# A recommendation tower: sums over d by halves, one s buffer, rows transposed earlier, and ten instead of nine products as three fp32r passes

**Profile.** How to read it: one execution, slowest core, us unless ns; L and a number is a source line. 1 busy time by engine, 2 the same in 40 slices (tenths; PEclk the granted TensorE clock), 3 DMA queues, 4 the chain that set the end, 5 groups by cost and what they waited for, 6 DMA issues and landing times.

```text
span 1583.7 us, 13928 instructions
## 1 busy us (share of the span) xinstructions
PE 1468.9 (93%) x4320; PEld 804.6 (51%) x4320; DVE 1430.1 (90%) x707; ACT 394.1 (25%) x309; POOL 1158.2 (73%) x643
## 2 busy tenths in 40 slices
PE   0069999999999999999999999999999999999999
PEld 0035555555555555555555555555555455555565
DVE  1068999999999999999999999999999999999972
ACT  0012222222222222222212222222212222222244
POOL 7788888888888888888888888888888888100000
PEclk9989999999999999999999999999999999999999
DMA  2588758676787758776787868676777768666300
GB/s 66 112 213 211 174 152 194 164 182 160 200 190 180 190 148 193 171 171 162 198 191 183 186 158 194 162 179 165 186 190 180 190 144 191 161 165 169 80 0 1
DMA packets 112522, 257.54 MB, mean 163 GB/s; under 512 B 19691, under 2 KB 54224, under 8 KB 112485
## 3 DMA queue, kind: packets, MB, share of 16 engines
q1 hardware_dynamic: 92054, 251.84, 63.6%
q0 software_dynamic: 20448, 5.45, 3.7%
HBM read 236.50 MB, written 20.72 MB: 162 GB/s over the span
## 4 chain that ended last, share of the span: by engine, by line
DVE 27%; PE 26%; DMA 20%; issue 15%; SPq 8%; POOL 2%; ACT 1%; DVEq 0%; ACTq 0%; POOLq 0%
DVE unit_ring L701 23%; PE ps L418 17%; DMA x_tiles<-x_rows 11%; DMA x_rows<-x_stage 6%; PE ps L429 5%; SPq L334 3%; SPq L320 3%; DMA y_rows<-l_out 2%; POOL emb L387 2%; SPq L350 2%; DVE low_ring L741 2%; DVE l_out L780 2%; ACT l_out L583 1%; PE ps L492 1%; PE ps L493 0%
## 5 line engine op out<-in xcount | busy, mean ns | idle before, releaser
L387 POOL DMA_INDIRECT emb<-in_tbl,ids_ring x624 | 1148.9, 1841 | 190.2 <-issue 190.2
L418 PE MATMUL ps<-unit_ring,w_sb 128*128 128x512 f32 (+1 forms) x2304 | 1029.5, 598 | 46.5 <-DVE unit_ring L701 43.3
L701 DVE TENSOR_TENSOR unit_ring<-s_tiles,t_tiles 128x2048 f32<-128x2048 f32 x320 | 717.1, 2285 | 12.8 <-PE ps L418 7.8
L418 PEld LDWEIGHTS ps<-unit_ring,w_sb 128*128 128x128 f32 (+1 forms) x2304 | 432.5, 191 | 558.1 <-issue 490.6
L570 ACT ACTIVATE high_ring<-unit_ring 128x2048 fp32r<-128x2048 f32 (+1 forms) x160 | 279.0, 1744 | 869.3 <-DVE unit_ring L701 869.1
L741 DVE TENSOR_TENSOR low_ring<-unit_ring,high_ring 128x2048 fp32r<-128x2048 f32 (+1 forms) x160 | 331.4, 2071 | 2.5 <-ACT high_ring L570 2.5
L701 DVE TENSOR_TENSOR unit_ring<-x_tiles 117x2048 f32<-117x2048 f32 (+1 forms) x128 | 252.9, 2020 | 87.4 <-DMA x_tiles<-x_rows 87.1
L429 PE MATMUL ps<-high_ring,w_high 128*128 128x512 f32 (+1 forms) x576 | 243.2, 503 | 0.0
L429 PE MATMUL ps<-high_ring,w_low 128*128 128x512 f32 (+1 forms) x576 | 179.3, 393 | 0.0
L429 PE MATMUL ps<-low_ring,w_high 128*128 128x512 f32 (+1 forms) x576 | 177.9, 390 | 0.0
L429 PEld LDWEIGHTS ps<-high_ring,w_high 128*128 128x128 f32 (+1 forms) x576 | 109.1, 189 | 86.8 <-issue 76.4
(11 more groups left out here) (40 smaller groups left out, 184.8 us busy)
## 6 DMA issues: line engine op xcount, KB each, us to landing
s_tiles<-x_rows SPq DMA_DIRECT2D x160, 512.0 KB, 16.1
x_tiles<-x_rows SPq DMA_DIRECT2D x160, 468.0 KB
t_tiles<-y_rows SPq DMA_DIRECT2D x128, 512.0 KB, 7.7
emb<-in_tbl,ids_ring POOLq DMA_INDIRECT x624, 7.1
x_rows<-x_stage SPq DMA_DIRECT2D x32, 256.0 KB, 7.9
y_rows<-l_out SPq DMA_DIRECT2D x32, 256.0 KB, 3.0
x_rows<-x_stage SPq DMA_DIRECT2D x16, 128.0 KB, 7.1
x_rows<-x_stage SPq DMA_DIRECT2D x32, 56.0 KB, 7.6
```

Source lines behind the costliest of these rows:

```text
L387: nc.gpsimd.indirect_dma_start(out=emb[i % EMBS][:, f * D:(f + 1) * D], out_offset=None, in_=tables[f], in_offset=bass.IndirectOffsetOnAxi ...
L418: mm = nc.tensor.matmul(acc[:, cols], weights[:, order.index(pair), :], unit_ring[0:rows, slot, n, cols], start=(first and n == 0), stop=( ...
L701: nc.vector.tensor_tensor(out[:, 0:len(unit), :], operand(left, [a for a, _ in unit]), operand(right, [b for _, b in unit]), ALU.mult).the ...
```

**Old kernel.**

- time, median of 3 runs: 1587.52 us (1583.36 to 1589.44)
- the profiled execution: time, span: 1585.52 us, 1583.7 us
- TensorE busy: 1468.9 us, 93%
- VectorE busy: 1430.1 us, 90%
- GpSimd busy: 1158.2 us, 73%; 624 gathers, mean 1841 ns, 0.30 us of issue before each, 7.1 us to landing
- busy from 700 to 900 us: TensorE 197.88, VectorE 198.65, ScalarE 51.44, GpSimd 172.88 us
- reductions over d (L780): 61.1 + 34.1 + 33.9 us busy
- transposes (L410): first start 54.8, then 122.15 and 211.95, last 1370.9 us
- granted TensorE clock: 0.995 of full speed

**Computes.**

```python
def _cin_layer(h, h0, W, b):
    z = jnp.einsum('bhd,bmd->bhmd', h, h0)
    z = z.reshape(z.shape[0], -1, z.shape[-1])
    y = jnp.einsum('oc,bcd->bod', W, z) + b[None, :, None]
    return jax.nn.relu(y)
e = jnp.stack([tbl_0[ids[:, 0]], ..., tbl_38[ids[:, 38]]], axis=1)
y0 = _cin_layer(e, e, W0, b0)                              # 128 outputs
next_hidden, direct0 = (y0[:, :64, :], y0[:, 64:, :])
direct1 = _cin_layer(next_hidden, e, W1, b1)               # 128 outputs
z = jnp.sum(jnp.concatenate([direct0, direct1], axis=1), axis=-1)
h = jnp.concatenate([z, dense_ctx], axis=1)
h = jnp.maximum(h @ W_top1 + b_top1, 0.0)
h = jnp.maximum(h @ W_top2 + b_top2, 0.0)
y = h @ W_top3
```

**Patch.** Seven things, in one diff.

- The sums over d are made by additions of halves: three levels for layer 0 once a tile (both halves of d lie on different partitions of `direct0`), four for layer 1. All seven come between the units of layer 1 of half 0.
- Layer 0's outputs are taken from PSUM in two instructions, `hidden` and `direct0`.
- `s_tiles` has one buffer instead of one for each half, reloaded while layer 1 runs.
- The units of layer 0 change places: (1,4) and (2,4) are now the split ones, (3,4) is plain. Per half-tile 10 of 27 products are split, before 9.
- The transposes of tile i+2 come before layer 1 of half 1 of tile i; before, those of tile i+1 came after layer 0 of half 1. The `emb` buffers stay two, and so do the gathers.
- Staging, writing and loading of x move with them, and SyncE computes its addresses ahead of its waits.
- The weights of the dense layers come into `x_tiles` instead of `s_tiles`.

```diff
-UNITS0 = [[(0, 2), (1, 2)], [(1, 4), (2, 4)], [(3, 4)], [(0, 1), (0, 3)]]
+UNITS0 = [[(0, 2), (1, 2)], [(3, 4)], [(1, 4), (2, 4)], [(0, 1), (0, 3)]]
 SPLIT_AT0, SPLIT_AT1 = (2,), (1, 3, 6, 8)
+LEVELS0, LEVELS1 = 3, 4
...
-        s_tiles = sb("s_tiles", [P, HALVES, RX, COLS])
+        s_tiles = sb("s_tiles", [P, RX, COLS])
...
 # SyncE
+            def tile(i, next_rows):
                 write_y(i + 1, 0)
                 load_t(i + 1, 0)
+                if next_rows:
+                    write_x(i + 2)
                 load_x(i + 1, 1, before(i, L1_ODD).units)
-                load_s(i + 1, 1, before(i, L1_ODD))
+                load_s(i + 1, 0, i, L1_ODD)
                 write_y(i + 1, 1)
                 load_t(i + 1, 1)
+                if next_rows:
+                    load_x(i + 2, 0, before(i + 1, L1_EVEN).units)
+                load_s(i + 1, 1, i + 1, L1_EVEN)
...
 # TensorE
-                pe.wait_ge(l0_evacuated, i * HALVES + 1)
-                layer0(i, L0_ODD)
-                pe.wait_ge(x_staged, i + 1)
-                pe.wait_ge(next_gathered, count)
-                transpose_x(next_rows)
...
+            layer0_odd(0)
+            next_x(1, 1, 16 * F)
+            layer1_even(0)
+            layer0_even(0)
+            next_x(2, 0, 2 * (16 * F))
+            layer1_odd(0)
+            with pe.Fori(0, (TILES - EMBS) // EMBS - 1) as turn:
+                for n in range(EMBS):
+                    i = turn * EMBS + (n + 1)
+                    layer0_odd(i)
+                    layer1_even(i)
+                    layer0_even(i)
+                    next_x(i + 2, (n + 3) % EMBS, (turn + (n + 3) // EMBS + 1) * (16 * F))
+                    layer1_odd(i)
...
 # ScalarE
-                nc.scalar.activation(l0_cols, ps_0[:], ACT.Relu, bias=b0_sb[:]).then_inc(l0_evacuated, 1)
+                nc.scalar.activation(hidden[:], ps_0[0:H1, :], ACT.Relu, bias=b0_sb[0:H1]).then_inc(hidden_ready, 1)
...
+                nc.scalar.activation(direct0[h * H1:(h + 1) * H1, :], ps_0[H1:P, :],
+                                     ACT.Relu, bias=b0_sb[H1:P]).then_inc(l0_evacuated, 1)
...
 # VectorE
-                nc.vector.tensor_reduce(result, rows.rearrange("p d b -> p b d"), AX_X, ALU.add).then_inc(done, 1)
...
+            def sum0(i, level):
+                if level == 0:
+                    dve.wait_ge(l0_evacuated, i * HALVES + 2)
+                else:
+                    dve.wait_ge(sums0, i * LEVELS0 + level)
+                n = COLS >> (level + 1)
+                out = direct0[:, 0:n] if level < LEVELS0 - 1 else direct0_sums[:, bass.ds(i * P, P)]
+                nc.vector.tensor_tensor(out, direct0[:, 0:n], direct0[:, n:2 * n], ALU.add).then_inc(sums0, 1)
...
+            def sum1(i, level):
+                if level == 0:
+                    dve.wait_ge(l1_evacuated, i * HALVES + 3)
+                    pair = direct1
+                else:
+                    dve.wait_ge(sums1, i * LEVELS1 + level)
+                    pair = direct1[:, 0, 0:2 * (COLS >> level)].rearrange("p (a c) -> p a c", a=2)
+                out = pair[:, 0, :] if level < LEVELS1 - 1 else feat_a[:, bass.ds(i * P, P)]
+                nc.vector.tensor_tensor(out, pair[:, 0, :], pair[:, 1, :], ALU.add).then_inc(sums1, 1)
...
-                layer1(i, L1_EVEN, 0, (lambda: reduce1(i - 1, 1), lambda: reduce0(i, 1)))
+                layer1(i, L1_EVEN, 0, sums_of(i - 1, i))
                 layer0(i, L0_EVEN, i + 1, 0)
-                layer1(i, L1_ODD, 1, (lambda: reduce1(i, 0), lambda: reduce0(i + 1, 0)))
+                layer1(i, L1_ODD, 1)
```

More of the change, by code:

```diff
@@ L177, in interaction_kernel @@
         x_stage = sb("x_stage", [P, PIECES, P])
-        x_tiles = sb("x_tiles", [P0, NX, COLS])
-        s_tiles = sb("s_tiles", [P, HALVES, RX, COLS])
+        head_tiles = sb("x_tiles", [P, NX, COLS])
+        x_tiles = head_tiles[0:P0]
+        s_tiles = sb("s_tiles", [P, RX, COLS])
         t_tiles = sb("t_tiles", [P, HALVES, RY, COLS])
@@ L183, in interaction_kernel @@
         low_ring = sb("low_ring", [P, NSPLIT, 2, COLS], F32R)
[L185 to L188, removed]
+        hidden = sb("hidden", [H1, COLS])
+        direct0 = sb("direct0", [P, COLS])
+        direct1 = sb("direct1", [P, HALVES, COLS])
         w0_sb = sb("w0_sb", [P0, len(PLAIN0), OUT])
@@ L199, in interaction_kernel @@
         feat_b = sb("feat_b", [P, B])
+        direct0_sums = sb("direct0_sums", [P, B])
         wt3_sb = sb("wt3_sb", [P, M2])
@@ L208, in interaction_kernel @@
         w0_split_in = w0_split_in.rearrange("p (o n c) -> p o n c", o=2, c=OUT)
-        w1_split_in = l1_cols[:, 0:len(SPLIT1) * OUT]
+        w1_split_in = direct1[:, 0, 0:len(SPLIT1) * OUT]
         w1_split_in = w1_split_in.rearrange("p (n c) -> p n c", c=OUT)
-        wt1_sb = s_tiles[:, 0, 0, :].rearrange("p (a c) -> p a c", c=HID1)
-        wt2_sb = s_tiles[:, 0, 1, :].rearrange("p (a c) -> p a c", c=HID2)
+        wt1_sb = head_tiles[:, 0, :].rearrange("p (a c) -> p a c", c=HID1)
+        wt2_sb = head_tiles[:, 1, :].rearrange("p (a c) -> p a c", c=HID2)
         h1_sb = unit_ring[:, 0].rearrange("p n (q c) -> p (n q) c", c=BANK)
@@ L251, in interaction_kernel @@
         x_loaded = [sem(f"x_loaded{j}") for j in range(NX)]
-        s_loaded = [[sem(f"s_loaded{h}_{k}") for k in range(RX)] for h in range(HALVES)]
+        s_loaded = [sem(f"s_loaded{k}") for k in range(RX)]
         t_loaded = [[sem(f"t_loaded{h}_{j}") for j in range(RY)] for h in range(HALVES)]
@@ L259, in interaction_kernel @@
         splits_used = sem("splits_used")
+        hidden_ready = sem("hidden_ready")
         l0_evacuated = sem("l0_evacuated")
         l1_evacuated = sem("l1_evacuated")
-        reduced0 = sem("reduced0")
-        reduced1 = sem("reduced1")
+        sums0 = sem("sums0")
+        sums1 = sem("sums1")
+        sums0_moved = sem("sums0_moved")
+        feat_b_ready = sem("feat_b_ready")
         head_weights_in = sem("head_weights_in")
@@ L297, in s_view @@
             rows = x_dram[i]
-            return bass.AP(rows.tensor, rows.offset + k * (D * P) + h * COLS,
+            return bass.AP(rows.tensor, rows.offset + (F + k) * (D * P) + h * COLS,
                            [[0, UY], [RX * D * P, VX], [1, COLS]])
@@ L314, in write_x, with to @@
             def write_x(i):
+                def to(line, count, lines=P):
+                    return x_dram[i, line:line + (count - 1) * P + lines].rearrange("(t p) b -> p t b", p=lines)
+                whole = [to(copy * XD, PIECES - 1) for copy in range(2)]
+                last = [to(copy * XD + (PIECES - 1) * P, 1, LAST_PIECE) for copy in range(2)]
+                tail = to(2 * XD, TAIL_PIECES)
                 sp.wait_ge(x_staged, i + 1)
-                def write(line, first, count, lines=P):
-                    to = x_dram[i, line:line + (count - 1) * P + lines].rearrange("(t p) b -> p t b", p=lines)
-                    sp.dma_start(to, x_stage[0:lines, first:first + count, :]).then_inc(x_written, 16)
                 for copy in range(2):
-                    write(copy * XD, 0, PIECES - 1)
-                    write(copy * XD + (PIECES - 1) * P, PIECES - 1, 1, LAST_PIECE)
-                write(2 * XD, 0, TAIL_PIECES)
+                    sp.dma_start(whole[copy], x_stage[:, 0:PIECES - 1, :]).then_inc(x_written, 16)
+                    sp.dma_start(last[copy], x_stage[0:LAST_PIECE, PIECES - 1:PIECES, :]).then_inc(x_written, 16)
+                sp.dma_start(tail, x_stage[:, 0:TAIL_PIECES, :]).then_inc(x_written, 16)
             def load_x(i, h, last_use=None):
                 written = i * (16 * X_WRITES) + 16 * X_WRITES
+                views = [x_view(i, h, j) for j in range(NX)]
                 if last_use is not None:
@@ L333, in load_x, with load_s @@
                 for j in (2, 0, 1, 4, 3):
-                    sp.dma_start(x_tiles[:, j, :], x_view(i, h, j)).then_inc(x_loaded[j], 16)
-            def load_s(i, h, turn=None):
+                    sp.dma_start(x_tiles[:, j, :], views[j]).then_inc(x_loaded[j], 16)
+            def load_s(i, h, done=None, turn=None):
+                views = [s_view(i, h, k) for k in range(RX)]
                 for k in range(RX):
                     if turn is not None:
-                        sp.wait_ge(units_formed, turn.units + 2 * (k + 1))
-                    sp.dma_start(s_tiles[:, h, k, :], s_view(i, h, k)).then_inc(s_loaded[h][k], 16)
+                        sp.wait_ge(units_formed, before(done, turn).units + 2 * (k + 1))
+                    sp.dma_start(s_tiles[:, k, :], views[k]).then_inc(s_loaded[k], 16)
             def write_y(i, h):
-                sp.wait_ge(l0_evacuated, 2 * i + h + 1)
-                sp.dma_start(y_dram[i, h], l0_cols[0:H1, :]).then_inc(y_written[h], 16)
+                to = y_dram[i, h]
+                sp.wait_ge(hidden_ready, 2 * i + h + 1)
+                sp.dma_start(to, hidden[:]).then_inc(y_written[h], 16)
             def load_t(i, h):
```

(135 more changed lines are left out.)

22 lines of the change are left out of this document (6 added, 16 removed).

**Outcome.** Run time went up by 1.8%.

The changed kernel takes 1616.06 us in the median (1611.27 to 1618.11, 4 runs), the kernel before 1585.89 us in the same comparison. The ratio is 1.0185 with a 95% interval of 1.0168 to 1.0202: slower by 1.85%, about 30 us. The profiled execution has a span of 1615.5 us, before 1583.7.

What follows compares the result with a forecast made beforehand. The prediction took the gathers' pace, about 88.2 to 88.5 us a tile, to bound the kernel after a start stall: 197 + 13 x 88.3 = 1345, plus 254, gives span 1599. It predicted 1598 us, range 1577 to 1614.

Steps and rivals of the forecast that it cites:

- The stall: Tile 0, before layer 1's second half: TensorE waits for tile 2's gathers, about 28 us, with nothing to hide it.
- the saving of work: Steady tiles: less TensorE and VectorE work allows 86.5 to 87.5 us a tile instead of 89.1, worth 20 to 30 us.
- the 7 us for landing: Tile 0: tile 2's gathers are done near 190 us and land 7 us later.
- The pace of gathers, about 88.2 to 88.5, sets the tile: Steady tiles after the start: GpSimd's gathers, not TensorE or VectorE, set the tile time, about 88.2 to 88.5 us.
- the last half of tile 13: Near the kernel's end: this half starts at 197 + 13 x 88.3 = 1345 us, and 254 us follow it.
- One split product more: Each half-tile on TensorE: one plain product becomes three passes, saving 0.3 to 0.4 us, 11 us over 32 half-tiles.
- The other side: Steady tiles: gathers slip in between short additions, a tile takes 86.5 us, total about 1577 us; chance of faster 0.16.

**Why the prediction was wrong in its range, and right in its direction.**

The prediction was 1598 us (1577 to 1614), slower; 1616.06 us were measured, just above the range. The main causes of the slowdown are two, each worth 25 us or more by itself: a stall of 26 us in tile 0, where TensorE waits for the gathers of tile 2, and waits for `x_tiles` in every tile, because the loads of x leave late. With the stall taken away alone (only 10 of the 39 gathers of tile 2) the kernel took 1590.54 us; with the writes of the next rows moved behind the loads of x alone, 1588.04 us. Against these two losses, 25 and 28 us, stands the saving of work, some 23 us (1.8 us in each of 13 tiles, read with the writes moved), which leaves about the 30 us that the change cost.

- **The stall** was predicted with 28 us and its mechanism: the transposes of tile 2 now stand ahead of layer 1 of tile 0, and its gathers end near 190 us. Right: the wait was 25.9 us, and GpSimd went over to the next tile at 189.98 us. Only the 7 us for landing were too many: TensorE went on 1.5 us later. The gathers mostly took 1.90 us while VectorE multiplied and 0.94 when it had stopped, as priced. The Trainium skill's page "SBUF — State Buffer", "Who interferes with whom", says that a VectorE instruction with two inputs in SBUF contends with a GpSimd instruction that reads SBUF, and that `tensor_reduce` never contends on this chip. The traces agree with both, as a gather reads its offsets from `ids_ring` in SBUF: in the kernel before, a gather that began during a reduction took 0.94 us, those during multiplications mostly 1.90, some up to 3.04.
- **"The pace of gathers, about 88.2 to 88.5, sets the tile"** is the step that failed. After tile 0 TensorE never waits for a gather in the changed kernel. The ids transfer at the head of tile 3's gathers stands at 189.98 us and that of tile 14's at 1126.3, so 11 tiles of gathers took 936.3 us, 85.1 us each, faster than the tile of 89.8 us. The gathers gained mainly in VectorE's waits, during which they took 0.94 us. With 29 gathers less the later tiles stayed at 89.8 us. But the price was nearly right: with the writes moved, and hardly a wait left, the gathers took 87.2 us a tile, and TensorE, at 87.3, still did not wait for them. Only in the fastest kernel, at 87.2 us a tile, did TensorE wait for them, twice, for 0.8 and 2.4 us.
- **What stood in its place** the prediction put at nothing: VectorE's waits for `x_tiles`, which come from SyncE's queue and the order of arrival. The change puts the writes of tile i+2 (752 KB) ahead of the loads of x for the next layer 0, and makes the unit that needs the last load the second instead of the third. VectorE's waits for `x_tiles` went from 87.1 to 131.1 us. A tile took 89.8 us; the prediction had 88.3, and this term is 1.5 us times 13, about 20 us. The stall ended at 192.5 us instead of the 197 predicted and gave 4.5 us of it back. So the last half of tile 13, put at 1345 us, began at 1359.3.
- **The saving of work** was sized well: without those waits a tile was to take 86.5 to 87.5 us, and with the writes moved it took 87.3. The additions cost 64 us in all against 62 estimated. The Trainium skill's page "VectorE: DVE Perf Modes", "The TRN2 errata", gives (N + 151)/0.96 ns for an fp32 `tensor_tensor` addition. That is 2291 ns for 2,048 columns and, as an estimate by this formula, 1224 for 1,024; the traces have 2290 and 1222, so the rule holds here.
- **One split product more** was priced at 0.3 to 0.4 us a half-tile on TensorE. The price holds (a half-tile without transposes and without a wait of TensorE took 42.9 us with ten split products and 43.2 with nine), but it did not reach the end time: with the transposes one stretch later, the kernel with nine took 1570.47 us and the one with ten 1578.06. The tenth came with an order of units in which the second waits for the fifth load; which of the two costs the time no run shows.
- **The other side** named in the prediction (1577 us, gathers that slip in between the additions) had its condition fulfilled in part (the gathers kept ahead of TensorE, at 85.1 us a tile), and still did not come, since the loads of x were in the way. With the transposes one stretch later, which shortens the stall to 8 us, the kernel took 1578.06 us.

**What to carry to other kernels.**

Moving a stage ahead takes its slack from its producer once, at the start: look up when the first input that is needed earlier will be there, and count the whole gap. A queue that issues in order makes a prefetch compete with the load that is needed next, so the urgent load goes first, and the order of use should ask for the last load last, though here that alone gave only 3 to 7 us. When work is taken off two engines that are both full, look for what had been hidden just under them, transfers above all, before counting the saving.

**What the runs showed of the hardware.**

- An idle stretch lets GpSimd's gathers run twice as fast: 0.94 us each with VectorE stopped (from 171.55 us on), 1.90 us before. So part of a stall that waits for gathers shortens itself.
- TensorE's granted clock was 1.00 from 150 to 165 us, when it was busy throughout, 0.56 over the 25 us of the stall, when it had 0.48 us of work, and 0.94 over the next 40 us. 1.00 is the level of 2.4 GHz, and 0.56 means that it stood mostly at the lower one, 1.2 GHz. The toll after the stall was 1.3 us on 16 matmuls and 0.5 us on the five transposes ahead of them.
- Five loads of x left 17 us ahead of layer 0 in two kernels. With the loads of s some 11 us behind them, VectorE waited for the last of x for 0.7 us at most in the steady tiles; with the loads of s straight behind them and the DMA engines busy 1.00 of the time, 1.5 to 3.4 us. That the loads of s are the cause was not tried by itself.
